# A message-passing kernel: 63 instead of 57 row blocks of four segment sums are multiplied with a count matrix, 630 instead of 720 gathers a pass

### What is the reference?

```
# layer 0: two spline convolutions (mean over edges of 4 weighted rows of x @ W_k)
msg = einsum('es,eso->eo', basis, xw[src[:, None], widx]); agg = segment_sum(msg, dst)
# layer 1: normalised sum over neighbours
out = segment_sum(norm[:, None] * h[src], dst)                                  # sum pass 2
# layer 2: an MLP per edge, its messages summed
messages = mlp(concat(h[src], h[dst], edge_attr_32)); segment_sum(messages, dst)
# layer 3, three times, with batch norm between (linear, so it needs the sum of h[src])
m = concat([h[dst], h[src], ea]) @ W.T + b; h = relu(segment_sum(m, dst))      # sum passes 4, 5, 6
```

### What was edited?

The border between gathered and multiplied rows moves from 5,376 to 4,608: 12 gathered steps in 14 units, 21 dense steps. The build covers 71 groups instead of 64 (an odd one is added behind the paired loop). Two speeds of the product become one: each pair of units holds three dense steps (27 thirds, two and one a slot in turn) and two gathered ones, at five places of three slots each. The nine stages of a node step are put into those three slots: in the first sum pass (0 to 3), (4), (5 to 8), in the others (0 to 2), (3), (4 to 8). One buffer `DSUM` is left of two.

```diff
@@ -26,8 +26,11 @@
 QW = P - FEAT_E
 TERMS = 3
 SPLIT_W = TERMS * F
-GATHER_STEPS = 14
-GATHER_UNITS = 16
+GATHER_STEPS = 12
+GATHER_UNITS = 14
+GATHER_PAIRS = GATHER_UNITS // PAIR
+DENSE_PAIR = 3
+DENSE_SLOTS = PAIR * SLOTS // DENSE_PAIR
 THIRDS = 3
@@ -60,13 +63,13 @@
         self.last_tile = -(-edges // P)
         self.dense_row = ROWS_STEP * GATHER_STEPS
         self.dense_steps = self.steps - GATHER_STEPS
-        self.double_units = self.dense_steps - GATHER_UNITS
         self.gather_groups = GATHER_UNITS * UNIT
         self.gather_lag = GATHER_UNITS - GATHER_STEPS + TAIL
-        assert self.gather_lag == self.double_units + 1 and GATHER_UNITS % PAIR == 0
-        self.build_from = self.gather_groups - 1
+        assert self.dense_steps == DENSE_PAIR * GATHER_PAIRS and GATHER_UNITS % PAIR == 0
+        assert self.gather_lag == 2 * PAIR and GATHER_STEPS == PAIR * (GATHER_PAIRS - 2) + TAIL
+        self.build_from = self.gather_groups - 2
         self.build_groups = self.groups - self.build_from
-        assert self.build_groups % 2 == 0
+        assert self.build_groups % 2 == 1
         self.third = self.blocks // THIRDS
@@ -367,50 +369,45 @@
                 body(last, s, False, True)
                 node(s, last - z.lag)
 
-        early_stages = {0: (0,), 1: (1,), 2: (2,), 3: (3,), 4: (4, 5, 6), 5: (7, 8)}
-        late_stages = {5: (0, 1), 6: (2,), 7: (3,), 8: (4, 5, 6, 7, 8)}
-
-        def sum_steps(node, u, s):
-
-            gathers = not isinstance(u, int) or u >= z.gather_lag
-            for stage in early_stages.get(s, ()):
-                if gathers:
-                    node(stage, 2 * u - 2, u - z.gather_lag, None)
-                else:
-                    node(stage, 2 * u - 2, 2 * u - 2 + GATHER_STEPS, 0)
-            for stage in late_stages.get(s, ()):
-                d = u + z.double_units - 1 if gathers else 2 * u - 1
-                node(stage, 2 * u - 1, d + GATHER_STEPS, 1)
-
-        def sum_units(eng, body, node):
-
-            def slots(u):
-                for s in range(SLOTS):
-                    body(u, s)
-                    if not is_step(u, 0):
-                        sum_steps(node, u, s)
-
-            for u in range(z.gather_lag):
-                slots(u)
-            with eng.Fori(z.gather_lag, GATHER_UNITS - 1) as u:
-                slots(u)
-            slots(GATHER_UNITS - 1)
+        first_parts = {0: (0, 1, 2, 3), 1: (4,), 2: (5, 6, 7, 8)}
+        last_parts = {0: (0, 1, 2), 1: (3,), 2: (4, 5, 6, 7, 8)}
+
+        def sum_steps(n, node, w, i):
+
+            place, stages = i // 3, (first_parts if n == sum_passes[0] else last_parts)[i % 3]
+            late = not isinstance(w, int) or w >= 2
+            if late:
+                at = {0: (5 * w - 5, 3 * w - 1 + GATHER_STEPS, 0), 1: (5 * w - 4, 2 * w - 4, None),
+                      2: (5 * w - 3, 3 * w + GATHER_STEPS, 0), 3: (5 * w - 2, 2 * w - 3, None),
+                      4: (5 * w - 1, 3 * w + 1 + GATHER_STEPS, 0)}
+            elif w == 1:
+                at = {0: (2, 2 + GATHER_STEPS, 0), 2: (3, 3 + GATHER_STEPS, 0), 4: (4, 4 + GATHER_STEPS, 0)}
+            else:
+                at = {2: (0, GATHER_STEPS, 0), 4: (1, 1 + GATHER_STEPS, 0)}
+            if place in at:
+                for stage in stages:
+                    node(stage, *at[place])
+
+        def sum_pairs(eng, pair):
+
+            for w in range(2):
+                pair(w)
+            with eng.Fori(2, GATHER_PAIRS - 1) as w:
+                pair(w)
+            pair(GATHER_PAIRS - 1)
 
         def sum_tail(node):
 
-            o = 2 * GATHER_UNITS - 2
+            o = z.steps - TAIL - 1
             for s in range(SLOTS):
-                node(s, o, z.steps - 1, 1)
+                node(s, o, z.steps - 1, 0)
             for j in range(TAIL):
                 for s in range(SLOTS):
                     node(s, o + 1 + j, GATHER_STEPS - TAIL + j, None)
 
-        def thirds_at(u, s):
-
-            d = z.double_units
-            if isinstance(u, int) and u < d:
-                return [2 * (SLOTS * u + s), 2 * (SLOTS * u + s) + 1]
-            return [SLOTS * (u + d) + s]
+        def thirds_at(i):
+
+            return (3 * (i // 2), 3 * (i // 2) + 1) if i % 2 == 0 else (3 * (i // 2) + 2,)
 
         def units_of(lo, hi, eng, unit):
 
...
@@ -701,24 +698,29 @@
                         sp.wait_ge(dk_used, 2 * w + h - 1)
                         hold(sp)
                         load(2 * w + h, h)
+                sp.wait_ge(dk_used, z.build_groups - 2)
...
-                gb, i = first_group[n], sum_passes.index(n)
+                gb, i0 = first_group[n], sum_passes.index(n)
                 thirds_of = counts[0:z.thirds * P * z.third * P, :].rearrange("(q p c) o -> q p (c o)", p=P, c=z.third * P)
 
                 def load_third(q, b):
                     sp.dma_start(CB[b], thirds_of[bass.ds(q, 1)].rearrange("q p c -> (q p) c")).then_inc(third_in[b], 16)
 
-                def body(u, s):
-
-                    for x, q in enumerate(thirds_at(u, s)):
-                        b = (2 * s + x) % THIRDS if len(thirds_at(u, s)) == 2 else s % THIRDS
+                per_pair = DENSE_PAIR * NB * THIRDS
+
+                def next_thirds(w, i):
+
+                    for x in thirds_at(i):
+                        q = per_pair * w + x
                         if isinstance(q, int) and q + THIRDS >= z.thirds:
                             continue
-                        sp.wait_ge(third_done, z.thirds * i + q + 1)
+                        sp.wait_ge(third_done, z.thirds * i0 + q + 1)
                         hold(sp)
-                        load_third(q + THIRDS, b)
+                        load_third(q + THIRDS, x % THIRDS)
 
                 def node(s, o, k, half):
                     landed = None if half is not None else CREDIT_STORE + 16 * (gb + (k + z.gather_lag) * UNIT - 1)
@@ -734,16 +736,17 @@
                     sp.dma_start(HS, table.rearrange("(b p) c -> p b c", p=P)).then_inc(split_in, 16)
                 if n == 2:
                     for h in range(2):
-                        sp.wait_ge(counts_out[h], 16 * TILES * (z.build_groups // 2))
+                        sp.wait_ge(counts_out[h], 16 * TILES * (z.build_groups // 2 + 1 - h))
                         hold(sp)
                 for b in range(THIRDS):
                     load_third(b, b)
-                def node_then_load(u, s):
-                    if not is_step(u, 0):
-                        sum_steps(node, u, s)
-                    body(u, s)
-
-                sum_units(sp, node_then_load, lambda s, o, k, half: None)
+
+                def pair(w):
+                    for i in range(PAIR * SLOTS):
+                        sum_steps(n, node, w, i)
+                        next_thirds(w, i)
+
+                sum_pairs(sp, pair)
                 sum_tail(last_node)
                 sp.wait_ge(sem("sums_in"), since(f"n{n + 1}", "sums_in") + 16 * GATHER_STEPS)
                 hold(sp)
...
                 hold(pool)
+
+                def scatter(g, h):
+                    pool.wait_ge(counts_ready, g + 1)
+                    hold(pool)
+                    for j in range(TILES):
+                        nc.gpsimd.indirect_dma_start(
+                            counts, bass.IndirectOffsetOnAxis(ap=B[f"AD{h}"].bitcast(I32)[:, j:j + 1], axis=0),
+                            B[f"CV{h}"].bitcast(BF16)[:, 2 * j:2 * j + 1], None).then_inc(counts_out[h], 16)
+
                 with pool.Fori(0, z.build_groups // 2) as w:
                     for h in range(2):
-                        pool.wait_ge(counts_ready, 2 * w + h + 1)
-                        hold(pool)
-                        for j in range(TILES):
-                            nc.gpsimd.indirect_dma_start(
-                                counts, bass.IndirectOffsetOnAxis(ap=B[f"AD{h}"].bitcast(I32)[:, j:j + 1], axis=0),
-                                B[f"CV{h}"].bitcast(BF16)[:, 2 * j:2 * j + 1], None).then_inc(counts_out[h], 16)
+                        scatter(2 * w + h, h)
+                scatter(z.build_groups - 1, 0)
 
             def fast_pass(n):
                 kind, table, width, acc = passes[n]
...
@@ -1096,26 +1104,26 @@
                     if c == 0:
                         carry(n, g)
                     sum_chunk(n, s)
-                    at = thirds_at(u, s)
-                    for x, q in enumerate(at):
-                        inside = (2 * s + x) % SLOTS if len(at) == 2 else s
-                        step = (2 * u + (2 * s + x) // SLOTS) if len(at) == 2 else u + z.double_units
-                        w, r, b = inside // THIRDS, inside % THIRDS, inside % THIRDS
-                        if len(at) == 2:
-                            b = (2 * s + x) % THIRDS
-                        pe.wait_ge(third_in[b], 16 * (z.thirds // THIRDS * i + (q - b) // THIRDS + 1)
-                                   if isinstance(q, int) else
```

(93 more changed lines are left out.)

### What did one profiled run look like?

The page is one execution under the profiler, slowest core; times in us unless marked ns, Lnnn a source line. Parts: engine busy times, 40 slices in busy tenths (PEclk is TensorE's granted clock), DMA queues, the critical chain, the costliest instruction groups (busy, mean ns, idle before and its releaser), DMA issues. The chain is left out here.

```text
span 12165.4 us, 164494 instructions
## 1 busy us (share of the span) xinstructions
PE 7389.9 (61%) x47130; PEld 6315.5 (52%) x47130; DVE 5229.8 (43%) x11174; ACT 1294.4 (11%) x2960; POOL 8427.2 (69%) x8843
## 2 busy tenths in 40 slices
PE   4566666656556554111167756666666876876877
PEld 2444444434444443111167655555556866875866
DVE  6445555543555555666623234444442323223222
ACT  3201111110000000000000011111110000000000
POOL 0377777757777775666677767777776775775776
PEclk9888888877777776555588877777778988987988
DMA  7646666666666663000077744444446766865865
GB/s 290 257 140 202 191 204 196 195 205 198 205 211 216 204 220 100 1 1 1 17 260 264 233 123 120 121 121 122 121 121 232 266 222 214 279 221 182 314 228 195
DMA packets 916399, 2193.41 MB, mean 180 GB/s; under 512 B 309997, under 2 KB 523470, under 8 KB 802974
## 3 DMA queue, kind: packets, MB, share of 16 engines
q1 hardware_dynamic: 413950, 1320.40, 30.2%
q0 software_dynamic: 336000, 687.96, 20.4%
q10 hardware_dynamic: 166176, 181.80, 4.9%
HBM read 1644.03 MB, written 545.35 MB: 180 GB/s over the span
## 5 line engine op out<-in xcount | busy, mean ns | idle before, releaser
L843 POOL DMA_INDIRECT BIG<-t_cell,IDX x3330 | 3159.0, 949 | 1547.7 <-issue 1538.6
L1026 PE MATMUL PS<-BIG,OH 128*128 128x273 f32 (+3 forms) x12870 | 3155.2, 403 | 1353.3 <-DVE BIG L1843 984.0
L1026 PEld LDWEIGHTS PS<-BIG,OH 128*128 128x128 f32 (+1 forms) x12870 | 2442.6, 219 | 1930.8 <-issue 1435.4
L843 POOL DMA_INDIRECT BIG<-t_mp,IDX x2160 | 2053.1, 951 | 877.6 <-issue 865.4
L1115 PE MATMUL PS<-BIG 128*128 128x192 bf16 x22572 | 2227.4, 261 | 75.9 <-DMA BIG<-counts 73.8
L1115 PEld LDWEIGHTS PS<-BIG 128*128 128x128 bf16 x22572 | 2105.1, 104 | 124.7 <-issue 93.2
L843 POOL DMA_INDIRECT BIG<-t_p,IDX x1665 | 1597.2, 959 | 556.6 <-issue 555.4
L1843 DVE TENSOR_TENSOR BIG<-BIG,PS 128x1280 f32<-128x1280 f32 x666 | 989.2, 1485 | 1506.4 <-DMA BIG<-t_cell,IDX 1505.7
L1820 DVE TENSOR_TENSOR OH<-REL,PS 128x640 f32<-128x640 f32 (+1 forms) x1575 | 1268.9, 813 | 103.7 <-PE PS L1026 26.5
L825 POOL DMA_INDIRECT counts<-BIG x960 | 932.2, 971 | 492.7 <-issue 273.3
L1060 PE MATMUL PS<-BIG 128*128 128x128 f32 x3330 | 632.5, 356 | 800.8 <-DVE BIG L1850 792.6
(11 more groups left out here) (215 smaller groups left out, 5599.2 us busy)
## 6 DMA issues: line engine op xcount, KB each, us to landing
BIG<-counts SPq DMA_DIRECT2D x684, 1056.0 KB
t_cell<-BIG SPq DMA_DIRECT2D x198, 1280.0 KB, 5.3
counts<-BIG SPq DMA_DIRECT2D x37, 4884.0 KB
BIG<-in_dst_row ACTq DMA_DIRECT2D x333, 240.0 KB, 3.3
BIG<-t_cell,IDX POOLq DMA_INDIRECT x3330
BIG<-t_mp,IDX POOLq DMA_INDIRECT x2160
BIG<-in_ef ACTq DMA_DIRECT2D x333, 80.0 KB
BIG<-t_p,IDX POOLq DMA_INDIRECT x1665
```

The lines of the kernel that those rows point to most:

```text
L843: nc.gpsimd.indirect_dma_start(to[:, j, :], None, table, bass.IndirectOffsetOnAxis(ap=IDX[:, at, column:column + 1], axis=0)).then_inc(gat ...
L1026: last = nc.tensor.matmul(WIN[:, 0:out_w], hot[:, j * P:(j + 1) * P], src[:, j, :], start=False, stop=(c == CHUNKS - 1 and j == CT - 1))
```

### How long did it take before?

| what | before |
|---|---|
| median of three runs | 12152.77 us (12142.07 to 12161.24) |
| profiled execution | 12167.19 us, span 12165.4 us |
| GpSimd busy | 8427.2 us (69%) |
| TensorE busy | 7389.9 us (61%) |
| VectorE busy | 5229.8 us (43%) |
| TensorE clock granted, mean | 0.792 |
| bytes read / written in HBM | 1644.03 / 545.35 MB |

### Faster or slower?

Run time stayed within half a per cent, down by 0.2%.

The changed kernel took 12136.99 us (11 runs, 12109.79 to 12144.08) against 12156.22 us of the kernel before, run beside it (11 runs): a ratio of 0.998, interval 0.9972 to 0.9989. That is 19 us less, where some 253 us less were forecast. The profiled execution of the changed kernel was its fastest, 12109.79 us with a span of 12108.0 us.

The account below looks back on a forecast made before the run. GpSimd's gathers were taken to bound the four sum passes: 452 us saved less 148 us of longer build gives 304 us, or 11,849 us; some 50 us lost to TensorE's waits makes 11,900 us, range 11,835 to 12,010.

Parts of the forecast that it names:

- The gathers set the pace: In the four sum passes, GpSimd's gathers are the bound at 1.26 us apiece; 90 fewer a pass save 452 us.
- The build: Serial build of the counts ahead of the first sum pass: seven more groups at 21.2 us add 148 us.
- The sum without losses, 304 us: Whole kernel, if GpSimd keeps its pace: 452 us saved less 148 us added, giving 11,849 us.
- the price of the stalls: Gathered steps in the sum passes: TensorE waits too; 58 us a unit, 20 us lost a pass, half hidden initially.
- TensorE's work: In a unit of the sum passes: 57 to 61 us at mean clock 0.90, almost exactly GpSimd's pace.
- strongest way to the other side: Sum passes: waits stop TensorE 6 us twice a unit, clock low, 68 us a unit, about 12,490 us; chance of slower 0.05.

### Why was the prediction wrong?

**The outcome and its main cause.** The change took 19 us off 12,156 us where some 253 us were forecast. It takes 90 gathers, 113 us, out of each of four passes, adds 149 us to the build ahead of them, and leaves 184 us of the passes' 452 us (by the profiled executions, which puts the gain at 35 us; the medians show 19). Nearly all of the rest was lost in one wait: TensorE stood at the transposes of the ten gathered steps of a pass, 119 us in the first sum pass and 58, 56 and 58 us in the others, since the load of a step's sums, its addition on VectorE and the transposes now lie in one slot. With that load alone issued one slot earlier the kernel took 11,864 us, 274 us less than the kernel before, and the four passes gave 433 of the 452 us: 249 of the 268 us that were lost came back.

**The gathers set the pace: right before the change, wrong after it.** The forecast read GpSimd as the bound, with TensorE busy 43.5 of the 56.6 us of a unit of 45 gathers. Before, TensorE waited 120 to 143 us a pass for gathers. The change uses up that slack from both sides: GpSimd's share of a pass falls by 113 us, and TensorE gets six more blocks to multiply. After it TensorE was busy 743 of 834 us in the second sum pass (mean granted clock 0.94, so mostly at the 2.4 GHz level). The slack that is left can be read with the earlier load: there TensorE waits 19 to 32 us a pass for gathers, less than the stalls took.

**The build: right.** Seven more groups at 21.2 us were to add 148 us; from first to last scatter the build grew from 1355 to 1504 us.

**The sum without losses, 304 us: right.** With the earlier load the kernel gained 274 us of them.

**The step that failed: the price of the stalls.** The prediction saw that a gathered step would now load, add and transpose in one slot and that TensorE would wait with it, but it charged 58 us for an average unit, against GpSimd's 56.6 us, and called half of the excess hidden: 20 us lost a pass, 40 us in all when halved, which it put at some 50. Lost were 452 - 184 = 268 us. Read from the starts of the products, the ten units with gathered steps took 66.8 us each in the first sum pass and 61.9, 61.7 and 60.6 us in the others; with the earlier load they took 57.7 and 56.0 to 56.4 us. TensorE's work was not the reason. The prediction put it at 57 to 61 us a unit, and with the earlier load TensorE was busy 49.6 to 52.6 us of one. So the work was priced too high and the stalls far too low, and the first error covered a part of the second.

The term can be worked out from the order of the stages. In the changed kernel the load lands 7.0 us after its issue in the third sum pass and 9.1 us in the first (medians), VectorE then needs 1.4 us for the sum, or 5.5 us with the normalisation in the first pass, and a slot with one third holds 3 us of products to set against it. That is 5.4 us a step in the third pass, where 5.6 were measured, and 11.6 us in the first, where 11.9 were measured. The kernel before already showed most of this: its loads landed after 5.1 us in the last three passes and 6.6 us in the first (medians), which gives 3.5 and 9.1 us a step, an estimate of 196 us for the forty steps before any slack is taken off. The wait of VectorE that the prediction read there instead, 51.5 us in twelve steps, was the wait left after a slot's head start, and so no measure of the wait without one. The prediction's strongest way to the other side had this mechanism, with 6 us twice a unit; it was twice a pair of units, and twice as long in the first pass.

**That a stall costs only what exceeds the slack** was shown from both ends. In the kernel before, packing a gathered step into one slot put 125 us of stalls into the first pass and 35 to 52 us into each other, and the time stayed (ratio 1.0002, 0.9992 to 1.0011). In the changed kernel, where the slack was nearly used up, the earlier load took some 255 us of the 291 us of stalls away and the passes became 249 us shorter. Giving the slots with gathered steps two thirds to multiply instead of one, with no less work and the load of the sums left in its slot (though behind one third's transfer instead of two), cut the stalls from 56 to 20 us in the third sum pass and the time to 11,984 us.

**The transfers were not the bound.** With the earlier load they ran at 303 to 313 GB/s in the passes, against 282 to 291 GB/s in the changed kernel, and TensorE's waits for the streamed thirds stayed at 24 us in the first pass and below 7 us in the others.

The Trainium skill, "DMA: Bandwidth & Descriptors", "Rules for kernel authors", says to issue a transfer early, compute, and wait on its semaphore late. The trace agrees: the same load one slot earlier cut VectorE's wait for it in the third sum pass from 99.0 to 16.9 us.

### What carries over to other kernels?

When work is moved off the engine that sets the pace, list what the next engine hid behind it: its stalls may have cost nothing so far, and here were paid nearly in full once the slack was gone. Price a stall by its chain within the slot (issue to landing, each dependent operation, less the work that the waiting engine has in between), not by the wait left where the load had a head start. A producer that runs at full pace is no proof that it is the bound: look at how far the consumer's last instruction lies behind the producer's last one.

### What was not expected of the hardware?

A load of 288 KB on the queue that also streams the thirds, 1056 KB each, took 7.0 us from issue to landing in the third sum pass and 9.1 us in the first (medians after the change). In the kernel before, loads of the same size took 5.1 us in the last three sum passes and 6.6 us in the first. In the steady part of the third sum pass the transfers moved 227 GB/s before and 283 GB/s after; no run shows whether that rate is what delays the load.

TensorE's mean granted clock rose where the stalls went, from 0.94, 0.94 and 0.93 in the last three passes to 0.98, 0.97 and 0.96 with the earlier load, and the same work took 10 to 20 us less busy time in each of them. So here the stalls came with a lower clock as well, which adds to their cost.
